# Gram of a recommendation tower: four samples per matmul, in rounds of 16

## The edit

Each sample gets 32 slots in `embT`, of which 5 are zero. One matmul takes four samples: 128 stationary columns (4 x 32) against 108 moving ones (4 x 27), and the four diagonal blocks of the product are the grams. A tile is eight rounds of 16 samples (four matmuls each) in two alternating PSUM buffers. A round is moved with four copies of 27x108. The rounds are spread, two at a time, over the first four half-lookups and over the four chunks of the MLP's first layer. GpSimd zeroes the slots once. The last tile's copies are shared by ScalarE and VectorE as before.

```diff
-        embT = sb("embT", [P, PAIR, F])
+        embT = sb("embT", [P, PAIR, SLOTS])
-        gram_ps = [... nc.psum_tensor(f"gram_ps{h}", [P, PER_QUAD, F], F32) for h in range(HALVES)]
+        gram_ps = [... nc.psum_tensor(f"gram_ps{b}", [P, ROUND, AT_ONCE, F], F32) for b in range(2)]
+        PORTIONS = M1
+        def portion(m):
+            return range(ROUNDS * m // PORTIONS, ROUNDS * (m + 1) // PORTIONS)
-            engine.wait_ge(gram_done, HALVES * (2 * i + p) + h + 1)
+            engine.wait_ge(gram_done, ROUNDS * (2 * i + p) + r + 1)
+            s = P * p + r * ROUND_SAMPLES
             for c in quads:
-                s = P * p + (h * NQUAD + c) * PER_QUAD
-                ins = copy(gram[0:F, :, s:s + PER_QUAD],
-                           gram_ps[h][QUAD * c:QUAD * c + F, :, :].rearrange("f s g -> f g s"))
+                ins = copy(gram[0:F, :, s + c:s + ROUND_SAMPLES:AT_ONCE],
+                           gram_ps[r % 2][QUAD * c:QUAD * c + F, :, c, :].rearrange("f j g -> f g j"))
+            pool.memset(embT[:, :, F:SLOTS], 0.0).then_inc(slots_filled, 1)
-                for q in range(PER_QUAD):
-                    for c in range(NQUAD):
-                        e = embT[:, P * p + (h * NQUAD + c) * PER_QUAD + q, :]
-                        mm = pe.matmul(gram_ps[h][QUAD * c:QUAD * c + F, q, :], e, e, start=True, stop=True)
-                mm.then_inc(gram_done, 1)
+                for r in rounds:
...
+                        pe.wait_ge(gram_moved, ROUNDS * (2 * i + p) + r - 1)
+                    for j in range(ROUND):
+                        s = P * p + r * ROUND_SAMPLES + j * AT_ONCE
+                        mm = pe.matmul(gram_ps[r % 2][:, j, :, :], embT[:, s:s + AT_ONCE, :], embT[:, s:s + AT_ONCE, 0:F],
+                                       start=True, stop=True)
+                    mm.then_inc(gram_done, 1)
             def look_up_phase(i, q=None, k=None):                # TensorE
-                    if k == 0 and m < HALVES:
-                        grams(i - 1, 1, m)
+                    if k == 0 and m < PORTIONS:
+                        grams(i - 1, 1, portion(m))
                     if m < len(halves):
                         look_up(q, *halves[m])
-                    if k != 0 and m < HALVES:
-                        grams(i - 1, 1, m)
+                    if k != 0 and m < PORTIONS:
+                        grams(i - 1, 1, portion(m))
-                    if grams_of is not None and m < HALVES:      # mlp, TensorE
-                        grams(grams_of, 0, m)
+                    if grams_of is not None:
+                        grams(grams_of, 0, portion(m))
             def look_up_phase(i, q=None, k=None):                # ScalarE
-                for h in range(HALVES):
-                    move_gram(i - 1, 1, h)
+                move_gram(i - 1, 1, range(ROUNDS))
                 if k == 1:
                     place_lookups(q, 0, 0)
```

More of the change, by code:

```diff
@@ L74 @@
 NQUAD = P // QUAD
-HALVES = 2
-PER_QUAD = P // HALVES // NQUAD
+SLOTS = QUAD
+AT_ONCE = NQUAD
+ROUND = 4
+ROUND_SAMPLES = ROUND * AT_ONCE
+ROUNDS = P // ROUND_SAMPLES
 PAIR = 2 * P
@@ L150, in tower @@
         turned = [ctx.enter_context(nc.psum_tensor(f"turned{b}", [P, GROUP, P], F32)) for b in range(2)]
-        gram_ps = [ctx.enter_context(nc.psum_tensor(f"gram_ps{h}", [P, PER_QUAD, F], F32)) for h in range(HALVES)]
+        gram_ps = [ctx.enter_context(nc.psum_tensor(f"gram_ps{b}", [P, ROUND, AT_ONCE, F], F32)) for b in range(2)]
         looked_ps = [ctx.enter_context(nc.psum_tensor(f"looked_ps{b}", [P, WIDE], F32)) for b in range(2)]
@@ L179, in tower @@
         w1_zero = sem("w1_zero")
+        slots_filled = sem("slots_filled")
         gram_done = sem("gram_done")
         gram_moved = sem("gram_moved")
-        last_moved = sem("last_moved")
+        last_moved = {e: sem(f"last_moved_{e}") for e in ("act", "dve")}
         last_packed = {q: sem(f"last_packed_{q}") for q in LAST_PACKS}
@@ L208, in tower, with move_gram_round @@
         block = ctx.enter_context(nc.Block())
-        def move_gram_half(engine, copy, moved, i, p, h, quads):
-            engine.wait_ge(gram_done, HALVES * (2 * i + p) + h + 1)
+        def move_gram_round(engine, copy, moved, i, p, r, quads):
+            engine.wait_ge(gram_done, ROUNDS * (2 * i + p) + r + 1)
+            s = P * p + r * ROUND_SAMPLES
             for c in quads:
-                s = P * p + (h * NQUAD + c) * PER_QUAD
-                ins = copy(gram[0:F, :, s:s + PER_QUAD],
-                           gram_ps[h][QUAD * c:QUAD * c + F, :, :].rearrange("f s g -> f g s"))
+                ins = copy(gram[0:F, :, s + c:s + ROUND_SAMPLES:AT_ONCE],
+                           gram_ps[r % 2][QUAD * c:QUAD * c + F, :, c, :].rearrange("f j g -> f g j"))
             ins.then_inc(moved, 1)
@@ L230, in pack_last @@
             engine.wait_ge(h1_done, M1 * LAST)
-            engine.wait_ge(last_moved, 2 * HALVES)
+            for moved in last_moved.values():
+                engine.wait_ge(moved, ROUNDS)
             for f, g, row, n in LAST_PACKS[queue]:
@@ L293, in pack @@
                         load_bottom(j + 1, b)
-                sp.wait_ge(gram_moved, HALVES * moved)
+                sp.wait_ge(gram_moved, ROUNDS * moved)
                 for f, g, row, n in TRIPLES:
@@ L371, in turn, with grams @@
                 mm.then_inc(group_turned, 1)
-            def grams(i, p, h, first=False):
+            def grams(i, p, rounds, first=False, last=False):
                 pe.wait_ge(group_placed, NG * (2 * i + p + 1))
@@ L378, in grams @@
                 pe.wait_ge(lookup_placed, NPLACES * (i + 1))
-                if not first:
-                    pe.wait_ge(gram_moved, HALVES * (2 * i + p - 1) + h + 1)
-                for q in range(PER_QUAD):
-                    for c in range(NQUAD):
-                        e = embT[:, P * p + (h * NQUAD + c) * PER_QUAD + q, :]
-                        mm = pe.matmul(gram_ps[h][QUAD * c:QUAD * c + F, q, :], e, e, start=True, stop=True)
-                mm.then_inc(gram_done, 1)
+                for r in rounds:
+                    if last and r >= 2:
+                        for moved in last_moved.values():
+                            pe.wait_ge(moved, r - 1)
+                    elif not (first and r < 2):
+                        pe.wait_ge(gram_moved, ROUNDS * (2 * i + p) + r - 1)
[4 more added lines that the diff above has]
+                    mm.then_inc(gram_done, 1)
             def look_up_phase(i, q=None, k=None):
@@ L439, in _ @@
             pe.wait_ge(identity_ready, 1)
+            pe.wait_ge(slots_filled, 1)
             for n in range(NL):
@@ L444, in _ @@
                     turn(0, p, g, True)
-            for h in range(HALVES):
-                grams(0, 0, h, True)
+            grams(0, 0, range(ROUNDS), True)
             look_up_phase(1, 1, 0)
@@ L457, in _ @@
             look_up_phase(LAST)
-            for h in range(HALVES):
-                grams(LAST, 0, h)
+            grams(LAST, 0, range(ROUNDS))
             mlp(LAST - 1, 0, turn_of=LAST)
-            for h in range(HALVES):
-                grams(LAST, 1, h)
+            grams(LAST, 1, range(ROUNDS), last=True)
             mlp(LAST, 1, P, 0)
@@ L485, in place_bottom @@
                 if not first:
-                    dve.wait_ge(gram_done, 2 * HALVES * i)
+                    dve.wait_ge(gram_done, 2 * ROUNDS * i)
                 dve.tensor_copy(embT[:, :, 0], bottom[b][:]).then_inc(bottom_placed, 1)
@@ L490, in place @@
                 if g == 0:
-                    dve.wait_ge(gram_done, HALVES * (2 * i + p - 1))
+                    dve.wait_ge(gram_done, ROUNDS * (2 * i + p - 1))
                 place_group(dve, dve.tensor_copy, i, p, g)
@@ L542, in _ @@
             turn_of_pair(LAST, 1)
-            for h in range(HALVES):
-                move_gram_half(dve, dve.tensor_copy, last_moved, LAST, 1, h, range(NQUAD // 2, NQUAD))
+            for r in range(ROUNDS):
+                move_gram_round(dve, dve.tensor_copy, last_moved["dve"], LAST, 1, r, range(NQUAD // 2, NQUAD))
         @block.scalar
@@ L582, in _, with move_gram @@
                 act.dma_start(tile[:], dram).then_inc(weights_loaded, 16)
[L584 to L587, removed]
+            def move_gram(i, p, rounds, first=False):
+                for r in rounds:
+                    if p == 0 and r == 0 and not first:
+                        act.wait_ge(z_packed, PACKED * i)
+                    move_gram_round(act, act.copy, gram_moved, i, p, r, range(NQUAD))
             def mlp(j, column, width=PAIR, grams_of=None, first=False):
@@ L597, in mlp @@
                                    bias=bias1[:, m:m + 1]).then_inc(h1_ready, 1)
-                    if grams_of is not None and m < HALVES:
-                        move_gram(grams_of, 0, m)
+                    if grams_of is not None:
+                        move_gram(grams_of, 0, portion(m))
```

(10 more changed lines are left out.)

## The computation

```python
e = jnp.stack([tbl_f[ids[:, f]] for f in range(26)], axis=1)       # 2048 x 26 x 128
all_emb = jnp.concatenate([bottom[:, None, :], e], axis=1)         # 2048 x 27 x 128
gram = jnp.einsum('bfd,bgd->bfg', all_emb, all_emb)
z = gram[:, TRIU_I, TRIU_J]                                        # 2048 x 351
h = jnp.concatenate([z, bottom], axis=1)                           # 2048 x 479
h = jnp.maximum(h @ W_top1 + b_top1, 0.0)                          # 512 wide
h = jnp.maximum(h @ W_top2 + b_top2, 0.0)                          # 256 wide
y = h @ W_top3
```

## The kernel as it stood

| | before |
|---|---|
| time, median of 3 runs | 433.2 us (432.52 to 437.21) |
| span of the profiled execution | 701.2 us |
| TensorE busy | 383.4 us |
| of it gram (L384) | 108.7 us |
| idle in front of the gram matmuls | 260.4 us |
| ScalarE busy | 153.0 us |
| VectorE busy | 168.3 us |
| mean granted clock of TensorE | 0.732 |

### Its profile

How to read it: one execution, slowest core, us unless ns; L and a number is a source line. 1 busy time by engine, 2 the same in 40 slices (tenths; PEclk the granted TensorE clock), 3 DMA queues, 4 the chain that set the end, 5 groups by cost and what they waited for, 6 DMA issues and landing times.

```text
span 701.2 us, 12532 instructions
## 1 busy us (share of the span) xinstructions
PE 383.4 (55%) x5364; PEld 294.9 (42%) x5364; DVE 168.3 (24%) x375; ACT 153.0 (22%) x264; POOL 286.0 (41%) x299
## 2 busy tenths in 40 slices
PE   1550931691845829268193663728638194562587
PEld 0440720571724617146171542616426173441476
DVE  3440910160311502125030330304304050010220
ACT  1240210440302403032030421205012041210343
POOL 6545677027063360723607144170442706335001
PEclk9885875695775958569586785857859587595599
DMA  5456232032011310103102041020310211111100
GB/s 144 131 124 173 70 98 53 11 95 53 12 42 28 102 49 8 51 21 100 49 9 53 22 107 39 18 54 23 99 38 21 52 25 44 28 31 45 26 12 13
DMA packets 29295, 38.06 MB, mean 54 GB/s; under 512 B 8954, under 2 KB 19169, under 8 KB 29244
## 3 DMA queue, kind: packets, MB, share of 16 engines
q0 software_dynamic: 9312, 18.94, 10.6%
q1 hardware_dynamic: 16944, 16.78, 8.9%
q10 hardware_dynamic: 2988, 1.56, 0.8%
HBM read 34.16 MB, written 0.01 MB: 49 GB/s over the span
## 4 chain that ended last, share of the span: by engine, by line
PE 52%; issue 41%; DMA 4%; ACT 2%; SPq 0%; DVE 0%; ACTq 0%; DVEq 0%
PE looked_ps L358 18%; PE gram_ps L384 15%; PE mlp_ps L416 9%; PE turned L370 5%; PE mlp_ps L428 4%; DMA gram<-tbl 3%; ACT embT L560 1%; PE mlp_ps L436 1%; ACT gram L215 1%; SPq L233 0%; DMA z<-gram 0%; ACT staged L553 0%; DVE onehot L479 0%; ACT parts L566 0%; ACT embT L225 0%
## 5 line engine op out<-in xcount | busy, mean ns | idle before, releaser
L335 POOL DMA_INDIRECT rows<-tbl,ids_now x288 | 282.1, 980 | 359.4 <-DVE ids_now L470 252.0
L384 PE MATMUL gram_ps<-embT 128*27 128x27 f32 x4096 | 108.7, 206 | 260.4 <-issue 252.1
L384 PEld LDWEIGHTS gram_ps<-embT 128*27 128x27 f32 x4096 | 75.8, 117 | 299.3 <-issue 298.6
L358 PE MATMUL looked_ps<-onehot,parts 125*128 125x512 f32 x512 | 143.3, 431 | 50.9 <-issue 27.2
L479 DVE TENSOR_SCALAR onehot<-ids_wide,row_number 128x512 fp32r<-128x512 int32 x256 | 106.9, 483 | 149.7 <-PE looked_ps L358 122.2
L215 ACT COPY gram<-gram_ps 27x432 f32<-27x432 f32 x124 | 63.4, 511 | 357.8 <-PE gram_ps L384 331.1
L358 PEld LDWEIGHTS looked_ps<-onehot,parts 125*128 125x128 f32 x512 | 101.3, 207 | 75.7 <-issue 54.1
L225 DVE COPY embT<-turned 128x512 f32<-128x512 f32 (+2 forms) x84 | 49.6, 592 | 339.7 <-PE turned L370 339.5
L416 PE MATMUL mlp_ps<-z,w 126*128 126x256 f32 (+1 forms) x216 | 56.0, 401 | 1.9 <-DMA z<-gram 1.9
L370 PE MATMUL turned<-identity,rows 128*128 128x128 f32 x288 | 53.0, 301 | 2.5 <-issue 2.0
L416 PEld LDWEIGHTS mlp_ps<-z,w 126*128 126x128 f32 x216 | 41.7, 218 | 7.4 <-DMA z<-gram 2.2
(11 more groups left out here) (18 smaller groups left out, 41.0 us busy)
## 6 DMA issues: line engine op xcount, KB each, us to landing
ids_wide<-ids_looked SPq DMA_DIRECT2D x32, 256.0 KB
rows<-tbl,ids_now POOLq DMA_INDIRECT x288
gram<-tbl SPq DMA_DIRECT2D x6, 500.0 KB
bottom<-bottomT SPq DMA_DIRECT2D x8, 128.0 KB
gram<-tbl ACTq DMA_DIRECT2D x2, 500.0 KB
z<-gram SPq DMA_DIRECT2D x7, 78.0 KB
w<-W ACTq DMA_DIRECT2D x1, 512.0 KB
z<-gram SPq DMA_DIRECT2D x7, 69.0 KB
```

The source lines that it names most:

```text
L335: pool.indirect_dma_start(rows[p][:, GATHERED.index(f), :], None, tables[f - 1], bass.IndirectOffsetOnAxis(ap=ids_now[p][:, f - 1:f], axis=0),
L358: mm = pe.matmul(looked_ps[n % 2][:], parts[0:VROWS, n, part, HALF_CHUNKS * half + c, :], onehot[half][0:VROWS, c, :], start=(half == 0 an ...
L384: mm = pe.matmul(gram_ps[h][QUAD * c:QUAD * c + F, q, :], e, e, start=True, stop=True)
```

## Expected

The prediction took TensorE, working in program order with the gram on its path, to set the time. It summed 433 - 101 (old gram) + 100 (wide records) + 18 (waits) - 10 (clock) = 440 us, and predicted 439 us, range 414 to 457 us.

## Timing with the edit

Change in run time: +12.1%.

The changed kernel takes 487.3 us against 432.9 us (medians of four runs), 54 us more. The ratio on record is 1.121, 95% interval 1.115 to 1.128.

The account below looks back on a forecast made before the run.

Parts of the forecast that it names:

- TensorE sets the time: TensorE works in program order with the gram on its path; the change removes the gram's estimated 101 us of the timed run.
- The wide matmul's price: TensorE's gram: 1024 added records of 108 columns at about 0.10 us each, about 100 us in all.
- The staging wait: Six lookup phases: ScalarE's moves, placing and staging delay the fifth half-lookup, about 3 us new waiting in each, 18 us.
- The copies: ScalarE's 512 gram moves at 0.26 us each: copies double from 63.4 us, off the path in the MLP, not in lookups.
- a credit of 10 us: TensorE's clock: a steadier stream without the gram's pauses keeps it up, 10 us taken off the time.
- The forecast's own way to a faster kernel: Small instructions lose 125 us when timed and staging waits stay under 1 us: about 412 us; faster by over 1%: 0.32.

## Review

### Why the prediction was wrong

The time came out at 487.3 us; 439 us was forecast, with a range up to 457 us. The direction was the one held likelier, but not for its reason: the forecast set the gram's loss and gain at nearly the same (101 and 100 us) and had the slowdown from new waits. The size was far off.

**The main cause.** Before the change, GpSimd's 288 indirect gathers set the pace, about 45 us a pair, and TensorE had slack. With 168 of the gathers left out of both kernels ("with few gathers" below), the kernel before fell from 432 to 398 us, and the changed one stayed at 488 us. So the change lengthened the path of TensorE, with the waits for ScalarE in it, by 90 us: the first 34 us were hidden by the gathers, and the rest is the slowdown. Most of the 90 us is TensorE's own work in the gram: with few gathers its busy time there rose from 52.0 to 134.0 us, and TensorE's idle time by 11 us. At full clock the 1024 wide records come to 113 us, 0.11 us each; the rest includes records at a lower clock, as sixteen that took 3.72 us at a granted clock of 0.50.

**The step that failed: "TensorE sets the time", with the gram at about 101 us, taken as what remained of the timed run.** What remained held the waiting for rows too: 34 us came back when 168 gathers were left out, and the small gram was busy for 52 us where few gathers held it. Even those 52 us were not to be had. Leaving out 70% of the small gram matmuls left the time at 431.3 us, beside 431.4 us for the whole kernel, and TensorE then waited 66.1 us for rows. So the 101 us that the forecast took off were next to nothing, and of the wide matmul's price only as much was free as the gathers hid. The profiled execution misled: in its 701 us GpSimd seemed to wait 252 us for others, so the gathers looked idle:

```profile
L335 POOL DMA_INDIRECT rows<-tbl,ids_now x288 | 282.1, 980 | 359.4 <-DVE ids_now L470 252.0
```

The same row gave a warning: 288 gathers with a mean of 980 ns and some 0.3 us between two are about 370 us, against a timed run of 433 us.

**The wide matmul's price, 0.10 us a record, "about 100 us in all".** A record stepped on after 0.11 us at full clock, 113 us in all, and with the stretches at a lower clock its busy time was 134.6 us. The price of a record was about right, the busy time a third above the forecast's sum. What was wrong is what stood against it: with the small matmul put back alone, 64 small records of 32 samples took 0.95 us, where sixteen wide records for the same samples took 1.77 us. At the wide records' rate (108 columns in 0.11 us) 27 columns would take 28 ns, and a small record passed every 15 ns, so by this estimate about two ran at once. The Trainium skill says, on "TensorE: Matmul & The Clock Gate", Part 3: Packing small matmuls, that matmuls in different tiles of the array run at once. The trace agrees as far as that estimate goes. The old form already put four samples side by side, each into a 32-row quarter of PSUM of its own, without the three quarters of the product that nobody reads. The Trainium skill's page "Perfetto Trace Analysis", Optimizing Tensor Performance, holds larger matmuls to be more efficient where possible; here the measurement went the other way.

**The staging wait, "about 3 us in each" lookup phase, 18 us.** This was right: six waits, 22.3 us. What was left out of it is the clock behind the waits: the eight lookup records that follow took 2.54 to 3.75 us instead of 2.07 us, the slowest of them at a granted clock of 0.50.

**The copies, 0.26 us each.** They took 0.34 us, 168 us in all instead of about 130 us. With one of four copies left, the kernel took 466.0 us, so they were worth some 21 us of the changed time.

**The clock, a credit of 10 us.** The forecast expected a steadier stream to keep it up. With few gathers, the mean granted clock was 0.906 before and 0.905 after, and the lookups were busy for 147.7 us instead of 140.4 us. So there was nothing to credit there. With all gathers it was 0.885 to 0.897 in the timed runs of the kernel before that list it, and 0.908 or 0.909 in the changed one's, where TensorE no longer waits for rows.

**What the sum did not have: the waits between rounds and the last pair.** With the small matmul put back into the rounds, the kernel took 455.4 us, 24 us more than the kernel before, and TensorE waited 25.7 us for the copies of its rounds. In the last pair nothing is left to hide two alternating buffers and copies that wait for the packing (the DMAs into `z`) of the pair before: with few gathers, the stretch from the pair's first gram matmul to the MLP behind it took 7.6 us before and 16.5 us after, waits and wide records together.

The parts overlap and do not add up. Putting back the small matmul gave 32 us; its last gather ended only 4.5 us later than with 70% of the small grams left out of the kernel before, so the gathers left little more to gain before they end. Thinning the copies gave 21 us, with the last gather still 14.8 us late. The forecast's own way to a faster kernel, 412 us, does not follow from its terms: 433 - 125 + 100 + 6 - 10 is 404 us.

### What to carry to other kernels

Before pricing a change on the busiest engine, add up every engine's own stream (count times mean plus the gap between two) and hold it against the timed run, not against the span of a profile that was stretched. Here an engine with slack took 34 us of new work free, until its path passed the real limit; from there on every microsecond counted, and what it still owed when the limiter ended came on top. And before merging small matmuls, look at the step from one to the next, not at the duration of one.

### What the hardware showed that was not expected

The profiled execution of the kernel before took 701 us, 268 us over its timed runs, with 252.1 us of "issue" in front of its gram matmuls. Two kernels with the same 4096 gram records showed no such stretch: with few gathers the span was 397.5 us and that idle time 16.2 us; with the small matmuls in rounds 453.8 us and 4.3 us. So the number of records alone does not make it. What does was not tested and stays open.
